# ScalarE's order in stage 4: step sizes and decay ahead of the tanh of c and the gelus

## The edit

In the three steady steps ScalarE now runs `steps_act` (exp and ln) and `decay_act` right behind the tanh of b and ahead of the tanh of c, the routing's sigmoids and the gelus. The counts of the tanh of c move to a semaphore of their own, `act_c`, so `act_a` is counted 13 times in each batch; all waits are renumbered to match. On VectorE the routing gates move out of `scan_dve` to a place behind the statistics of the first normalization (`beside` in `normal`, line 1453), or, in a step without that normalization, behind `scan_dve`. The prologue of the stage keeps its order. The diff, with the renumbered waits left out:

```diff
             def scan_act_2(i, r):
                 n = 2 * i + r
                 for k in range(KD):
                     act.wait_ge(pe_a, now(12, n, 10 + k))
-                    act.activation(ct[:, k], bank(2 * k, 2), ACT.Tanh, bias=c_b[:, k:k + 1]).then_inc(act_a, 1)
+                    act.activation(ct[:, k], bank(2 * k, 2), ACT.Tanh, bias=c_b[:, k:k + 1]).then_inc(act_c, 1)
...
                 scaled_act(i, r)
                 if scan:
                     scan_act_1(*nxt)
+                    steps_act(*nxt)
+                    decay_act(*nxt)
                     scan_act_2(*nxt)
                 if b >= 1:
                     gates_act(b - 1)
-                if scan:
-                    steps_act(*nxt)
                 gelu_act(i, r)
-                if scan:
-                    decay_act(*nxt)
                 turned_act(i, r)
...
                 then(dve.scalar_tensor_tensor(out=l, in0=z, scalar=-1.0, in1=z, op0=ALU.mult, op1=ALU.min))
-                if n >= 2:
-                    gates(n - 2)
-                dve.wait_ge(act_a, now(15, n, 13))
+                dve.wait_ge(act_a, now(13, n, 11))
                 then(dve.scalar_tensor_tensor(out=dt, in0=z, scalar=0.0, in1=l, op0=ALU.max, op1=ALU.add))
...
                 if scan:
                     scan_dve(*nxt)
-                elif b >= 1:
-                    gates(b - 1)
+                last_gates = lambda: gates(b - 1) if b >= 1 else None
                 if first:
-                    first_dve(i + 1, r)
+                    first_dve(i + 1, r, beside=last_gates)
+                else:
+                    last_gates()
                 if scan:
                     states_dve(*nxt)
                     gate_dve(*nxt)
```

More of the change, by code:

```diff
@@ L333, in build_program @@
         act_a = sem("act_a")
+        act_c = sem("act_c")
         act_b = sem("act_b")
@@ L761, in scan_pool_1 @@
                 n = 2 * i + r
-                pool.wait_ge(act_a, now(15, n, 9))
+                pool.wait_ge(act_a, now(13, n, 9))
                 pool.wait_ge(dve_a, now(15, n, 6))
@@ L774, in scan_pool_2 @@
                     pool.wait_ge(dve_a, now(15, n, 10 + k))
-                    pool.wait_ge(act_a, now(15, n, 14 + k))
+                    pool.wait_ge(act_c, now(2, n, 1 + k))
                     pool.tensor_tensor(ct[:, k], ct[:, k], state[:, k], ALU.mult).then_inc(pool_a, 1)
@@ L1067, in rates_act @@
                 act.wait_ge(prep5_act, 3)
-            act.sem_inc(act_a, 15)
+            act.sem_inc(act_a, 13)
+            act.sem_inc(act_c, 2)
             act.sem_inc(act_b, 6)
@@ L1111, in steps_act @@
                 act.activation(l, l, ACT.Exp).then_inc(act_a, 1)
-                act.wait_ge(act_a, now(15, n, 12))
+                act.wait_ge(act_a, now(13, n, 10))
                 act.activation(l, l, ACT.Ln, bias=1.0).then_inc(act_a, 1)
@@ L1559, in conv_dve @@
                 for k in range(KD):
-                    dve.wait_ge(act_a, now(15, n, 2 + k))
+                    dve.wait_ge(act_a, now(13, n, 2 + k))
                     then(dve.tensor_scalar(mixed[:, k], xpad[:, k, 0:S], taps[:, k, 0:1], tap_b[:, k:k + 1], ALU.mult, ALU.add))
@@ L1568, in scan_dve @@
                 then = step(dve_a, [now(15, n, 6)])
-                dve.wait_ge(act_a, now(15, n, 7))
+                dve.wait_ge(act_a, now(13, n, 7))
                 then(dve.scalar_tensor_tensor(out=l, in0=z, scalar=-1.0, in1=z, op0=ALU.mult, op1=ALU.min))
-                if n >= 2:
-                    gates(n - 2)
-                dve.wait_ge(act_a, now(15, n, 13))
+                dve.wait_ge(act_a, now(13, n, 11))
                 then(dve.scalar_tensor_tensor(out=dt, in0=z, scalar=0.0, in1=l, op0=ALU.max, op1=ALU.add))
@@ L1582, in states_dve @@
                 for k in range(KD):
-                    dve.wait_ge(act_a, now(15, n, 15))
+                    dve.wait_ge(act_a, now(13, n, 13))
                     then(dve.tensor_tensor_scan(state[:, k], decay[:, k], v[:, k], 0.0, ALU.mult, ALU.add))
@@ L2092, in inner_pe @@
             def inner_pe(i, r):
-                pe.wait_ge(act_a, now(15, 2 * i + r, 1))
+                pe.wait_ge(act_a, now(13, 2 * i + r, 1))
                 project(0, in_w, 0, T_a, pe_a)
@@ L2099, in gates_pe @@
                 for m in range(KD):
-                    pe.wait_ge(act_a, now(15, n, 2 + m))
+                    pe.wait_ge(act_a, now(13, n, 2 + m))
                     project(2 * m, in_w, 2 + m, T_a, pe_a)
@@ L2111, in scan_pe_1 @@
                 for m in range(KD):
-                    pe.wait_ge(act_a, now(15, n, 4 + m))
+                    pe.wait_ge(act_a, now(13, n, 4 + m))
                     project(2 * m, dt_w, m, mixed, pe_a)
                 for m in range(KD):
-                    pe.wait_ge(act_a, now(15, n, 6 + m))
+                    pe.wait_ge(act_a, now(13, n, 6 + m))
                     project(2 * m, b_w, m, mixed, pe_a)
@@ L2120, in scan_pe_2 @@
                 for m in range(KD):
-                    pe.wait_ge(act_a, now(15, n, 8 + m))
+                    pe.wait_ge(act_a, now(13, n, 8 + m))
                     project(2 * m, c_w, m, mixed, pe_a)
@@ L2125, in mix_pe @@
                 n = 2 * i + r
-                pe.wait_ge(act_a, now(15, n, 15))
+                pe.wait_ge(act_c, now(2, n, 2))
                 pe.wait_ge(dve_a, now(15, n, 14))
@@ L2185, in step4_pe @@
                     if scan:
-                        pe.wait_ge(act_a, now(15, b + 1, 4))
+                        pe.wait_ge(act_a, now(13, b + 1, 4))
                     else:
```

## The computation

```python
nx = layernorm(x, ln1_g, ln1_b)
x_proj, gate = split(nx @ in_W + in_b)
mixed = depthwise_conv(x_proj, dw_W) + dw_b            # three taps along time
dt = softplus(mixed @ dt_W + dt_b)                     # step sizes
bt = tanh(mixed @ b_W + b_b)
ct = tanh(mixed @ c_W + c_b)
a = -exp(a_log)
# over time t:
state = exp(dt_t * a) * state + dt_t * b_t * m_t       # exp(dt * a) is the decay
y_t = (c_t * state + d_skip * m_t) * sigmoid(g_t)
x2 = x + y @ out_W + out_b
h = layernorm(x2, ln2_g, ln2_b)
x3 = x2 + gelu(h @ f1_W + f1_b) @ f2_W + f2_b
x = layernorm(x + x3)
top_vals, top_ids = top_k(x @ router_w.T + router_b, 2) # then softmax, experts, sum
```

## Where the time went without the edit

| | before |
|---|---|
| median of 3 runs | 2219.12 us (2215.23 to 2226.11) |
| the profiled execution, time | 2223.14 us |
| the profiled execution, span | 2221.4 us |
| mean granted TensorE clock, share of full speed | 0.923 |
| busy: TensorE, VectorE, ScalarE, GpSimd | 82%, 64%, 50%, 14% |
| one table load of ScalarE in stage 4 | 1.28 us |
| the max-and-add of VectorE that makes dt | 2.29 us |
| the three steady steps of stage 4 begin about at | 1556, 1656 and 1767 us |

### Profiler output for the unedited kernel

The page is one execution under the profiler, slowest core; times in us unless marked ns, Lnnn a source line. Parts: engine busy times, 40 slices in busy tenths (PEclk is TensorE's granted clock), DMA queues, the critical chain, the costliest instruction groups (busy, mean ns, idle before and its releaser), DMA issues.

```text
span 2221.4 us, 29474 instructions
## 1 busy us (share of the span) xinstructions
PE 1825.9 (82%) x8694; PEld 1065.1 (48%) x8787; DVE 1415.4 (64%) x2541; ACT 1114.5 (50%) x1619; POOL 313.3 (14%) x224
## 2 busy tenths in 40 slices
PE   7974799999999999998589999893888785639883
PEld 5651345555555555554455556552454544425551
DVE  4875688888888888885357667734475646211113
ACT  3554799999999999996111111122414140111113
POOL 0000000000000000000112111103332635322232
PEclk9985999999999999999689999996999797859997
DMA  4653321112111111110700110100010201023345
GB/s 123 179 144 89 100 70 60 58 59 65 64 61 64 61 64 62 65 61 15 214 19 24 43 47 9 48 19 0 19 38 22 75 17 55 27 94 96 96 100 165
DMA packets 184124, 149.47 MB, mean 67 GB/s; under 512 B 89415, under 2 KB 155839, under 8 KB 184068
## 3 DMA queue, kind: packets, MB, share of 16 engines
q1 hardware_dynamic: 175716, 140.15, 20.5%
q0 software_dynamic: 7680, 8.56, 2.0%
q10 hardware_dynamic: 672, 0.07, 0.0%
HBM read 94.44 MB, written 54.44 MB: 67 GB/s over the span
## 4 chain that ended last, share of the span: by engine, by line
PE 42%; issue 21%; DVE 16%; ACT 10%; POOL 5%; SPq 4%; DMA 1%; DVEq 1%; ACTq 0%; POOLq 0%
PE banks L1913 8%; PE banks L2243 5%; PE banks L1858 5%; PE banks L2077 5%; DVE arena L1369 4%; PE banks L1871 4%; ACT arena L958 3%; PE banks L1893 3%; DVE arena L1385 3%; PE banks L2249 2%; DVE arena L1459 2%; ACT arena L937 1%; PE banks L1882 1%; PE banks L2130 1%; POOL x_by_expert L748 1%
## 5 line engine op out<-in xcount | busy, mean ns | idle before, releaser
L1369 DVE SCALAR_TENSOR_TENSOR arena<-arena,banks 128x1024 f32<-128x1024 f32 x256 | 310.1, 1219 | 70.4 <-ACT arena L958 59.7
L1385 DVE CUSTOM_DVE_ANT_0 arena<-arena,banks 128x1024 f32<-128x1024 f32 x256 | 306.7, 1218 | 24.1 <-PE banks L1913 8.5
L972 ACT ACTIVATE arena<-arena 128x1024 f32<-128x1024 f32 x256 | 291.9, 1144 | 21.3 <-DVE arena L1385 19.6
L958 ACT ACTIVATE arena<-banks 128x1024 f32<-128x1024 f32 x256 | 261.5, 1028 | 51.0 <-PE banks L1893 37.6
L1858 PEld LDWEIGHTS banks<-arena 128*128 128x128 f32 x2048 | 231.7, 141 | 91.1 <-issue 64.3
L1858 PE MATMUL banks<-arena 128*128 128x128 f32 x2048 | 270.6, 275 | 3.5 <-ACT arena L937 1.3
L1913 PE MATMUL banks<-arena 128*128 128x512 bf16 x977 | 248.7, 383 | 27.6 <-DVE arena L1385 12.5
L2077 PE MATMUL banks<-arena 128*128 128x512 f32 x448 | 208.0, 625 | 24.1 <-ACT arena L1077 7.2
L937 ACT ACTIVATE arena<-banks 128x512 f32<-128x512 f32 x336 | 191.5, 599 | 12.5 <-PE banks L1858 12.5
L1893 PE MATMUL banks<-arena 128*128 128x512 bf16 x466 | 150.7, 399 | 49.8 <-DVE arena L1369 23.6
L2021 PE MATMUL banks<-arena 128*128 128x512 f32 x384 | 172.9, 600 | 3.4 <-ACT arena L1030 3.4
(11 more groups left out here) (226 smaller groups left out, 2521.0 us busy)
## 6 DMA issues: line engine op xcount, KB each, us to landing
arena<-in_L_attn_x SPq DMA_DIRECT2D x16, 512.0 KB, 4.8
arena<-q_planes SPq DMA_DIRECT2D x64, 128.0 KB
arena<-k_planes SPq DMA_DIRECT2D x64, 128.0 KB
q_planes<-arena SPq DMA_DIRECT2D x16, 384.0 KB, 3.1
k_planes<-arena SPq DMA_DIRECT2D x16, 384.0 KB, 4.3
arena<-q_planes SPq DMA_DIRECT2D x32, 192.0 KB
arena<-k_planes SPq DMA_DIRECT2D x32, 192.0 KB
arena<-fq_planes SPq DMA_DIRECT2D x96, 48.0 KB
```

The lines of the kernel that those rows point to most:

```text
L958: act.activation(sn[u % 2], bank(2 * (u % 2), 2), ACT.Sin, scale=SIN_SCALE).then_inc(sin_made, 1)
L972: act.activation(logits[:, u, :], logits[:, u, :], ACT.Exp, scale=-1.0, bias=nmax[:, u:u + 1], accum_out=rsum[:, u:u + 1]).then_inc(exp_ma ...
L1369: dve.scalar_tensor_tensor(out=logits[:, u, :], in0=sn[u % 2], scalar=10.0, in1=bank(2 * (u % 2), 2), op0=ALU.add, op1=ALU.mult).then_inc( ...
L1385: dve.tensor_tensor_reduce(out=logits[:, u, :], in0=logits[:, u, :], in1=bank(2 * (u % 2), 2), scale=1.0, scalar=3.0e38, op0=ALU.add, op1= ...
```

## A guess before measuring

TensorE's idle time before the mix was taken as the bound: 15.1 us less three times 1.4 is 10.9, plus 1.3 for the second mix, 12.2 off 2219.12: 2207 us, 8 in 10 between 2196 and 2217.

## On the chip

The edit hardly moved the run time (+0.39%).

The changed kernel takes 2231.88 us (median of 10 runs, 2225.27 to 2235.05) beside 2223.54 us of the kernel before in the same series (median of 10). The ratio is 1.0039, 95% interval 1.0021 to 1.0056: slower by some 8 us, where 12 us faster was forecast.

What follows compares the result with a forecast made beforehand.

Steps and rivals of the forecast that it cites:

- The gate stops being what the mix waits for: Stage 4, before TensorE's mix: VectorE's gate would no longer release it, ending idle time of 3.42, 8.26 and 3.42 us.
- the idle time of 15.1 us: TensorE's idle time before the mix over the three steady steps of stage 4, all of it forecast to go.
- the second mix gives 1.3 us more: TensorE's mix in the second step: 8.83 instead of 10.09 us, no longer following idle time, 1.3 us gained.
- The gelus start near 1608.8 instead of 1607.42: ScalarE, first step: gelus start later behind early exp, ln and decay, so each down product ends about 1.4 us later.
- The term of 3 x 1.4 = 4.2 us: Loss forecast on TensorE: each of three down products ends about 1.4 us later, taken off the 15.1 us gain.
- In the second step GpSimd's product comes 7 us earlier: GpSimd, second step: statistics and moved routing gates run earlier, sends begin near 1712, and the product comes 7 us earlier.
- in the third the sends end about when the product is due: GpSimd, third step: the sends start later, yet end about when the product is due; no us given.
- The strongest way to the other side: Gates behind the tanh of c hold back sends and product in steps two and three: about 2228 us; slower 0.06.

## Afterwards

### Why the prediction was wrong

The main cause: the change put ScalarE's gelus, and with them TensorE's down product, behind a wait for VectorE, and so took back more than it gave. Over the three steady steps the way from the tanh of b to the down product became 19.4 us longer, and the way from the down product to the turn 16.8 us shorter. With the decay alone put back behind the gelus, and all else as changed, the kernel took 2211.70 us in place of 2231.88, 0.9937 of the time before.

- **The gate stops being what the mix waits for, and the idle time of 15.1 us goes; the second mix gives 1.3 us more: right.** TensorE's wait in front of the mix went from 15.1 us over the three steps to none. The scan started 5 us earlier behind the tanh of b in steps one and two, not 8, and that was enough. From the end of the down product to the start of the turn the three steps took 16.8 us less, where 16.4 was forecast. The mixes alone became quicker than that (7.07 us each, in place of 8.83, 10.09 and 8.83), but the turn waits for VectorE's normalization, which starts when the down product ends, so TensorE's wait in front of the turn grew from 6.0 to 11.4 us.
- **The gelus start near 1608.8 instead of 1607.42, so each down product ends about 1.4 us later: the step that failed.** The term of 3 x 1.4 = 4.2 us measured 19.4. Behind the end of the tanh of b the gelus start 4.2, 5.6 and 5.6 us later than before (15.4 in sum), and the down product 5.8, 7.6 and 6.0 us later. (The pieces that the prediction lists add up to a start at 1608.4; the other 0.4 us it did not itemize.) Some 3.6 us of the 19.4 are what was forecast, 1.2 a step; the rest is three things.
  - Three us of each step, 9.0 in all, are dt. It was priced at 2.29 us, as in the trace before, but there it ran when GpSimd was idle. The new order puts it beside GpSimd's addition of x2, and it takes 5.27 us. With the addition moved away it took 2.29 us again and the kernel went from 1.0039 to 1.0014 of the time before. In the Trainium skill, "SBUF — State Buffer", section "SBUF: two separate sides", VectorE and GpSimd share one pair of ports as an exclusive lock, and a VectorE operation with two inputs in SBUF waits out a GpSimd operation that reads SBUF and began first. The trace agrees: the addition keeps its 3.82 us, and dt ends 2.15 us behind its end.
  - Some 1.4 us more in each of steps two and three, 2.8 in all, are a table load for the routing's sigmoid (1.28 us). Before, the tanh of c followed the tanh of b under the table loaded for the sigmoids. Now it follows an exp, and gets a table without the sigmoid. With the right table loaded first the kernel went to 0.9988 of the time before. The Trainium skill, "ScalarE: Activation LUTs", section "Table sets: the hidden batching unit", lists tanh both in the set of exp and in the set of sigmoid. The trace fits the second half: with the sigmoid's set loaded by hand the tanh ran under it, and the load of 1.28 us between tanh and sigmoid was gone. Of the first it shows only that a load stood between the decay's exp, which runs under the set of exp and ln, and the tanh (1.28 us).
  - The last 4.0 us are slower up products behind the longer wait: the third and fourth took 8.78, 9.11 and 9.24 us in place of 7.13, 7.13 and 8.83, in step one at 0.81 of the full clock in place of 1.00.
- **What the sum had no term for: TensorE's clock behind a new wait.** The prediction gave the clock only the 1.3 us of gain in the second mix. Behind the wait in front of the turn, and behind the new one of 6.1 to 7.7 us in front of the third up product, TensorE ran slower: beside the 4.0 us above, the turns and logits of step one, with the turn of the next normalization, took 12.98 us in place of 9.16. With dt and the table mended the gelus were nearly as late as forecast (1.2 for 1.4 us a step), and the kernel stood at 0.9988; with TensorE kept busy by useless matmuls in both gaps as well it stood at 0.9936, beside 0.9945 forecast. How much of that is the clock that this change lost stays open: the kernel before lost clock behind its waits too, the useless matmuls may have mended some of that, and they were not put into the kernel before.
- **In the second step GpSimd's product comes 7 us earlier: about half; in the third the sends end about when the product is due: wrong, and without a price.** In step two the product came 3.9 us earlier behind the tanh of b, in step three 1.1 us later. There the scan started 9.6 us earlier, and the product stood behind the sends until they ended at 1836.75, over 8 us after the scan (1828.31). Even so the gate was ready before the down product ended in each step.
- **The strongest way to the other side was named wrongly.** It was that the gates hold back the sends, at 2228 us. The time came out near it, 2231.88, but by chance: the mix waited for no gate in any step, and with gates and sends left where the change put them the kernel with the late decay was faster than before.

In the two traced executions the account closes: 16.8 us less behind the down product, 19.4 more ahead of it and 1.9 more in the rest of the three steps make the 4.5 us more of stage 4. The medians are 8.3 us apart; the difference to that was not traced to a line.

### What to carry to other kernels

Before work is moved up on one engine, ask what each of its inputs will run beside in the new place: a duration read from the old place holds only for the old neighbours. Moving a link of one chain ahead of another chain's makes the second wait for all that the first waits for; here the part that waited for another engine (the decay) was not worth having early, while with exp and ln early and the decay late the kernel took 0.9937 of the time before, though the mix waited 12.5 us again. The wait that is easiest to see need not be the one to remove. And a wait of TensorE can have a price beyond its length, in the matmuls behind it.

### What the runs showed of the hardware

- Behind its waits TensorE's next work often ran at a granted clock of 0.6 to 0.8, that is partly at 1.2 in place of 2.4 GHz: 16 pieces of an up product took 7.13 us at 1.00, 8.78 at 0.81 and 10.12 at 0.70. The length of the wait alone does not settle it: in one execution, with the first gap filled, these pieces took 10.12, 7.13 and 10.21 us at 0.70, 1.00 and 0.69 behind waits of 3.12, 3.31 and 3.31 us. Seven matmuls of no use in each of three steps, 6.3 us of work a step in gaps, took the kernel from 0.9988 to 0.9936 of the time before.
- A VectorE operation on two float32 inputs in SBUF of 128x2048 took 2.29 us alone and 5.27 us beside a GpSimd addition that had begun 0.70 us earlier; the addition took 3.82 us, as it did without it.
- A table load of ScalarE took 1.28 us and the next activation began 0.02 us behind it, in the middle of a chain.
